# Small elementwise work moved from VectorE to GpSimd, and the weight loads of the gate and up matmuls placed elsewhere, in a state-space layer with an FFN

### Which function is being tuned?

```python
def _layernorm(x, axis=-1, eps=1e-5): ...

# recurrent branch, xn = _layernorm(x), x is (16, 2048, 1024)
xp = xn @ in_proj_w.T + in_proj_b            # 1024 -> 4096
x1, x2 = jnp.split(xp, 2, axis=-1)           # 2048 channels each
u = silu(conv1d_depthwise(x1, conv_w, 4 taps, causal) + conv_b)
dt = jnp.exp(log_dt); A = jnp.exp(A_log)     # 16 states per channel
dA = jnp.exp(dt[:, None] * A); dB = dt[:, None] * B_param
def step(h, u_t):                            # 2048 steps
    h = dA * h + dB * u_t[..., None]
    return h, jnp.einsum('bdn,dn->bd', h, C_param)
s = (ys * silu(x2)) @ out_proj_w.T + out_proj_b

# FFN branch, integer weights scaled by 1/127, hidden size 3072
h = silu(xn @ wg.T) * (xn @ wu.T)
g = silu(h @ wd.T)
out = x + s * g
```

### Which lines change?

Three kinds of small operations go from VectorE's queue to GpSimd's, and signal on a new semaphore `sg`: the product of gate and up (`ev_hm`, 128x1024), the four diagonals of the convolution (`ev_cdiag`, 128x128) and the diagonal of each state (`ev_dg`, 128x128), which gets a wait for the release of its buffer. The first product of a state now waits for its diagonal and for its scan. `emit_f1` is split into a load and its matmuls. In each tile the loads are issued ahead of the input projection's loads and behind states 5 and 11, the matmuls behind states 1, 6 and 12; before, load and matmuls stood together ahead of state 0 (behind the input projection's loads) and behind states 6 and 12. In the second half two loads are issued first, and then one behind each unit's matmuls.

```diff
@@ -33,7 +33,7 @@
 RACE_CHECK = True
 
 ENGS = ("sync", "gpsimd", "vector", "scalar", "tensor")
-SEMS = ("q0", "qx0", "qx1", "qx2", "qx3", "qxg", "qxg2", "qxp", "qs",
+SEMS = ("sg", "q0", "qx0", "qx1", "qx2", "qx3", "qxg", "qxg2", "qxp", "qs",
         "qsx0",
         "qip0", "qip1", "qf0", "qf1", "qe0", "qe1", "qd0", "qd1",
         "sv", "ss", "st")
@@ -392,27 +392,34 @@
                 mh, sl = pending_hm.pop(0)
                 wh = [("ss", ev_mm_evac[(mh, 1, 1)])] + \
                     ([h_guard[0]] if mh == 0 else [])
-                ev_hm[mh] = op("vector",
+                ev_hm[mh] = op("gpsimd",
                                (lambda mh, sl: lambda e: e.tensor_tensor(
                                    bfa[:, 8192 + 1024 * mh:8192 + 1024 * (mh + 1)],
                                    s_sb[:, 2048 * sl:2048 * sl + 1024],
                                    s_sb[:, 2048 * sl + 1024:2048 * sl + 2048],
                                    ALU.mult))(mh, sl),
-                               waits=wh, inc="sv")
+                               waits=wh, inc="sg")
                 ev_hm_prev[0] = ev_hm[mh]
 
-        def emit_f1(u, cb, count):
-            for _ in range(count):
-                flush_hm()
-                if f1_idx[0] >= len(f1_units):
-                    return
-                mh, hi = f1_units[f1_idx[0]]
-                f1_idx[0] += 1
+        f1_pending = []
+
+        def emit_f1_load(u):
+            if f1_idx[0] >= len(f1_units):
+                return
+            mh, hi = f1_units[f1_idx[0]]
+            f1_idx[0] += 1
+            wnm, act = (("wgr", AF.Silu) if hi == 0 else ("wur", AF.Identity))
+            h = ws_f1.emit(dr[wnm][mh], extra_load_waits=f1_load_extra[0])
+            f1_load_extra[0] = []
+            f1_pending.append((mh, hi, act, h))
+
+        def emit_f1_mms(u, cb):
+            flush_hm()
+            if not f1_pending:
+                return
+            mh, hi, act, (slot, ts, ev_t, wst) = f1_pending.pop(0)
+            if True:
                 sl = mh % 2
-                wnm, act = (("wgr", AF.Silu) if hi == 0 else ("wur", AF.Identity))
-                slot, ts, ev_t, wst = ws_f1.emit(
-                    dr[wnm][mh], extra_load_waits=f1_load_extra[0])
-                f1_load_extra[0] = []
                 lastm = None
                 for p in range(2):
                     idx, fr = rot.acquire()
@@ -422,7 +429,7 @@
                         if k == 0:
                             w = [fr, (ts, ev_t)]
                             if p == 0 and hi == 0:
-                                w.append(("sv", ev_hm[mh - 2] if mh >= 2
+                                w.append(("sg", ev_hm[mh - 2] if mh >= 2
                                           else ev_hm_prev[0]))
                             if p == 0:
                                 w.append(("ss", ev_xnt_done))
@@ -518,12 +525,12 @@
                 w = []
                 if kk == 0:
                     w = [("st", ev_convmm.get(i - 1, 0)), ("sv", ev_halo)]
-                ev_cdiag[i] = op("vector",
+                ev_cdiag[i] = op("gpsimd",
                                  (lambda i, kk: lambda e: e.tensor_scalar_mul(
                                      bfb[:, 2052 + 128 * kk:2052 + 128 * (kk + 1)],
                                      sb["idbs"][:],
                                      sb["convws"][:, 4 * i + kk:4 * i + kk + 1]))(i, kk),
-                                 waits=w, inc="sv")
+                                 waits=w, inc="sg")
             uslot = bfb[:, 4096 + 2048 * (i % 2):4096 + 2048 * (i % 2) + 2048]
             ev_usl = 0
             for p in range(NPC):
@@ -533,7 +540,7 @@
                 for kk in range(4):
                     w = []
                     if kk == 0:
-                        w = [fr, ("sv", ev_cdiag[i]),
+                        w = [fr, ("sg", ev_cdiag[i]),
                              ("ss", ev_x1evac[(i, p)])]
                     lastc = op("tensor",
                                (lambda p, kk, psm: lambda e: e.matmul(
@@ -557,9 +564,9 @@
         emit_conv(0)
         for i in range(NI):
             uslot = bfb[:, 4096 + 2048 * (i % 2):4096 + 2048 * (i % 2) + 2048]
+            emit_f1_load(u)
             if i + 1 < NI:
                 emit_ip_slabs(i + 1)
-            emit_f1(u, 0, 1)
             for n in range(NST):
                 hs = bfb[:, 10240 + 2048 * (n % 2):10240 + 2048 * (n % 2) + 2048]
                 dg = bfb[:, 2564 + 128 * (n % 2):2564 + 128 * (n % 2) + 128]
@@ -577,16 +584,16 @@
                                      waits=[("ss", ev_usilu[i]),
                                             ("st", ev_hfree)],
                                      inc="sv")
-                ev_dg = op("vector",
+                ev_dg = op("gpsimd",
                            (lambda i, n, dg: lambda e: e.tensor_scalar_mul(
                                dg, sb["idbs"][:],
                                sb["cbt"][:, 16 * i + n:16 * i + n + 1]))(i, n, dg),
-                           inc="sv")
+                           waits=[("st", ev_hfree)], inc="sg")
                 lastd = None
                 for pc in range(NPC):
                     w = []
                     if pc == 0:
-                        w = [("sv", ev_dg)]
+                        w = [("sg", ev_dg), ("sv", ev_scan[(i, n)])]
                         if n == 0:
                             w.append(("sv", ev_gate.get(i - 1, 0)))
                     lastd = op("tensor",
@@ -596,12 +603,14 @@
                                    start=(n == 0), stop=(n == NST - 1)))(n, pc, dg, hs),
                                waits=w, inc="st" if pc == NPC - 1 else None)
                 ev_dmm[(i, n)] = lastd
+                if n in (1, 6, 12):
+                    emit_f1_mms(u, 0)
+                if n in (5, 11):
+                    emit_f1_load(u)
                 if n % 2 == 1 and n <= 11 and i + 1 < NI:
                     emit_ip_piece(i + 1, n // 2)
                 if n == 9 and i + 1 < NI:
                     emit_conv(i + 1)
-                if n in (6, 12):
-                    emit_f1(u, 0, 1)
             xgs = bfb[:, 16640:18688]
             sx2 = SX2_SLOT[i % 2]
             ev_gate[i] = op("vector",
@@ -635,7 +644,9 @@
                 emit_ip_piece(i + 1, 6)
                 emit_ip_piece(i + 1, 7)
 
-        emit_f1(u, 0, 99)
+        while f1_pending:
+            emit_f1_mms(u, 0)
+        flush_hm()
         ev_b_end_v = ev_gate[NI - 1]
         ev_xg_all0 = val("qsx0")
 
@@ -646,7 +657,12 @@
                 h_guard[0] = ("st", ev_f2_mm_last)
                 f1_load_extra[0] = []
                 g_guard[0] = ("sv", ev_g_done_v)
-                emit_f1(u, 1, 99)
+                emit_f1_load(u)
+                emit_f1_load(u)
+                while f1_pending or f1_idx[0] < len(f1_units):
+                    emit_f1_mms(u, 1)
+                    emit_f1_load(u)
+                flush_hm()
             ev_f1_all_hm = ev_hm_prev[0]
 
...
                                           waits=[("st", lastm),
-                                                 ("sv", ev_f1_all_hm)], inc="ss")
+                                                 ("sg", ev_f1_all_hm)], inc="ss")
                     rot.release(idx, "ss", ev_sevac[(m, p)])
                 ws_e.consumed(slot, lastm)
             ev_e_end = ev_sevac[(7, 1)]
...
                                 w.append(("sv", ev_g_done_v))
-                                w.append(("sv", ev_hm_prev[0]))
+                                w.append(("sg", ev_hm_prev[0]))
                         lastm = op("tensor",
                                    (lambda wst, k, p, psm: lambda e: e.matmul(
                                        psm[:, :], wst[:, 128 * k:128 * (k + 1)],
```

### What did one profiled run look like?

How to read it: one execution, slowest core, us unless ns; L and a number is a source line. 1 busy time by engine, 2 the same in 40 slices (tenths; PEclk the granted TensorE clock), 3 DMA queues, 4 the chain that set the end, 5 groups by cost and what they waited for, 6 DMA issues and landing times.

```text
span 4141.2 us, 31742 instructions; the slowest of 8 cores (4111.9 to 4141.2 us)
## 1 busy us (share of the span) xinstructions
PE 2778.1 (67%) x10544; PEld 1103.9 (27%) x10752; DVE 2580.9 (62%) x1507; ACT 774.1 (19%) x1159; POOL 169.9 (4%) x324
## 2 busy tenths in 40 slices
PE   2666666666666568788726666666666666677886
PEld 1222222222222123233312222222222222232333
DVE  2889888999889901000128999889988999010001
ACT  6111111111111111232161111111111111112311
POOL 0000000000000000010000000000000000000100
PEclk9878778778778789899958788778777886899998
DMA  3111011010111152634231110110101110526433
GB/s 92 28 21 21 18 23 29 18 21 18 31 21 21 21 132 51 165 59 72 48 128 26 20 21 18 29 23 18 21 18 31 20 21 21 132 52 170 64 69 79
DMA packets 84537, 195.52 MB, mean 47 GB/s; under 512 B 10272, under 2 KB 27040, under 8 KB 84384
## 3 DMA queue, kind: packets, MB, share of 16 engines
q0 software_dynamic: 46080, 109.07, 16.1%
q1 hardware_dynamic: 38304, 84.40, 6.1%
HBM read 268.93 MB, written 33.55 MB: 73 GB/s over the span
## 4 chain that ended last, share of the span: by engine, by line
PE 38%; issue 28%; DVE 20%; DMA 9%; ACT 3%; SPq 1%; POOL 0%; DVEq 0%; ACTq 0%; POOLq 0%
DVE bfb L573 16%; PE ps_a L430 6%; PE ps_y L593 5%; PE ps_a L479 4%; PE ps_a L780 4%; PE ps_b L430 4%; DMA bfa<-wgr 4%; PE ps_b L780 4%; DMA bfa<-wur 3%; PE ps_b L683 2%; PE ps_a L683 2%; DVE bfb L581 2%; PE ps_b L479 2%; PE ps_a L539 1%; PE ps_b L539 1%
## 5 line engine op out<-in xcount | busy, mean ns | idle before, releaser
L573 DVE TENSOR_TENSOR_SCAN bfb<-aa,bfb 128x2048 bf16<-128x2048 f32 x512 | 2261.8, 4418 | 242.9 <-PE ps_y L593 196.5
L593 PE MATMUL ps_y<-bfb 128*128 128x512 bf16 x2004 | 658.0, 462 | 734.2 <-DVE bfb L581 722.2
L430 PE MATMUL ps_a<-xnt,bfa 128*128 128x512 bf16 x1504 | 448.6, 448 | 271.5 <-DMA bfa<-wgr 143.2
L593 PEld LDWEIGHTS ps_y<-bfb 128*128 128x128 bf16 x2048 | 195.8, 107 | 1133.9 <-issue 1022.6
L723 DVE TENSOR_TENSOR bfb<-f32a,s_sb 128x1024 bf16<-128x1024 f32 x32 | 39.2, 1225 | 609.1 <-ACT f32a L789 609.1
L430 PE MATMUL ps_b<-xnt,bfa 128*128 128x512 bf16 x1506 | 388.2, 401 | 2.1 <-ACT s_sb L443 0.4
L479 PE MATMUL ps_a<-xnt,bfa 128*128 128x512 bf16 x1000 | 356.6, 516 | 8.3 <-ACT xnt L363 3.5
L396 DVE TENSOR_TENSOR bfa<-s_sb 128x1024 bf16<-128x1024 bf16 x96 | 66.0, 688 | 420.8 <-ACT s_sb L443 420.8
L430 PEld LDWEIGHTS ps_a<-xnt,bfa 128*128 128x128 bf16 x1536 | 162.9, 110 | 529.8 <-issue 416.6
L479 PE MATMUL ps_b<-xnt,bfa 128*128 128x512 bf16 x1008 | 285.1, 430 | 1.4 <-issue 0.7
L443 ACT ACTIVATE s_sb<-ps_a,cnss 128x512 bf16<-128x512 f32 x192 | 131.9, 687 | 770.8 <-PE ps_a L430 769.4
(11 more groups left out here) (54 smaller groups left out, 1485.0 us busy)
## 6 DMA issues: line engine op xcount, KB each, us to landing
f32a<-x SPq DMA_DIRECT2D x64, 512.0 KB, 7.5
bfa<-wgr POOLq DMA_DIRECT2D x96, 256.0 KB, 3.7
bfa<-wur POOLq DMA_DIRECT2D x96, 256.0 KB, 4.2
bfb<-wdr POOLq DMA_DIRECT2D x32, 768.0 KB, 6.8
bfa<-winr POOLq DMA_DIRECT2D x64, 256.0 KB, 3.6
xg_spill<-bfb SPq DMA_DIRECT2D x32, 512.0 KB, 2.6
bfa<-woutr POOLq DMA_DIRECT2D x32, 512.0 KB, 5.4
bfb<-xg_spill SPq DMA_DIRECT2D x128, 128.0 KB, 5.3
```

The lines of the kernel that those rows point to most:

```text
L430: (lambda wst, k, cb, p, psm: lambda e: e.matmul(psm[:, :], wst[:, 128 * k:128 * (k + 1)], xnt[:, 2048 * k + 1024 * cb + 512 * p: 2048 * k ...
L573: (lambda i, n, hs, uslot: lambda e: e.tensor_tensor_scan(hs, sb["aa"][:, 16 * i + n:16 * i + n + 1].broadcast_to([128, T]), uslot, 0.0, A ...
L593: (lambda n, pc, dg, hs: lambda e: e.matmul(ps["y"][:, 512 * pc:512 * (pc + 1)], dg, hs[:, 512 * pc:512 * (pc + 1)], start=(n == 0), stop= ...
```

### What were the times without the change?

| | before |
|---|---|
| time, median of 2 runs | 4149.03 us (4147.83 to 4150.22) |
| the profiled execution's own time | 4142.74 us |
| its span, slowest core | 4141.2 us (the cores: 4111.9 to 4141.2) |
| TensorE busy | 2778.1 us (67%) |
| VectorE busy | 2580.9 us (62%) |
| ScalarE busy | 774.1 us (19%) |
| GpSimd busy | 169.9 us (4%) |
| mean granted TensorE clock, slowest core | 0.832 of full speed |

### Faster or slower?

New time over old: 1.0638, so slower.

The change makes the kernel slower by 6.4%: the ratio to before is 1.0638, 95% interval 1.0619 to 1.0658, which is about 4414 us for the 4149 us of before; the runs behind it took 4402.52 to 4413.42 us. The profiled execution took 4406.24 us, with a span of 4404.7 us (the cores: 4389.0 to 4404.7).

What follows compares the result with a forecast made beforehand. VectorE was taken to set the pace in the scan stage, its scans filling 2262 of 4141 us. Gains of 314 us against GpSimd costs of 461 us made it 147 us slower, about 4296 us, range 3840 to 4450.

Steps and rivals of the forecast that it cites:

- Early loads: Scan stage, first scans of each channel tile: loading gate weights earlier ends TensorE's wait, returning some 185 of 196.5 us.
- VectorE's freed slots: Scan stage: VectorE saves 75 us for 512 state diagonals, 21 us for convolution diagonals, 33 us for 48 products.
- State diagonals: Scan stage: 512 diagonals on GpSimd each hold the next scan 0.46 us, costing 235 us; VectorE's slots return 75 us.
- Convolution diagonals: Scan stage: 128 on GpSimd hold scans 0.5 us each, 64 us; late convolution stalls 3 us per tile, 96 us.
- Products: Scan stage, first half: 48 gate-up products on GpSimd hold scans 1.4 us each, 66 us; VectorE's slots return 33 us.
- the second half's products: Second half: gate-up products on GpSimd run beside matmuls and cost little; no size given.
- The rival: Scan stage: scans and GpSimd don't hold each other up, about 3840 us; chance 0.35 for faster by over 2%.

### Why was the prediction right in direction, and where its sizes were off?

**The main cause.** VectorE's scan and a GpSimd operation that reads SBUF didn't run side by side: of the 397 state diagonals that started under a scan, 393 end 0.40 us behind the end of a scan, and all 46 products that did so end 1.91 us behind one. GpSimd so gets through about one operation for each scan, and the change gives it, per tile of 16 scans, 16 state diagonals, 4 convolution diagonals and 1.5 products. Whatever stands in its queue ahead of a diagonal makes that diagonal late, then TensorE's products, then a scan. The number that shows it: with memsets of the same outputs in the same queue places, waits and signals, which read nothing, the ratio to before was 0.9418 instead of 1.0638, about 3908 instead of 4414 us; four memsets took 0.63 us inside a scan, where four diagonals took 10.06 us or more.

**The direction and the mechanism were right, the direction partly by luck.** The prediction forecast 4296 us in a range of 3840 to 4450 us, a loss of 147 us, on the assumption that GpSimd's operations wait for the running scan and then hold the next one. Measured were about 4414 us by the ratio, a loss of 265 us, and 4406.24 us in the profiled execution. The assumption rested on no row of the kernel before. The sum came out on the slow side because of its largest cost, 235 us for state diagonals that hold scans up by 0.46 us each. Measured was 0.11 us each, 56 us; with that, the same sum has 282 us of cost against 314 us of gain, and forecasts a faster kernel, about 4117 us. What in fact made it slower were terms that the sum had too small: operations late in the queue.

The Trainium skill, "SBUF — State Buffer", section "Who interferes with whom", says that a VectorE instruction with two SBUF inputs contends with a GpSimd instruction that reads SBUF and not with one that only writes it; the traces agree on both, with diagonals of mostly 4.46 us under scans, 0.60 us beside an idle VectorE, and memsets of 0.20 us under scans.

**Early loads: right.** The prediction said that gate and up weights loaded earlier would end a wait ahead of each tile's third scan and return 185 us. With all operations on VectorE and only the loads and matmuls moved, the kernel took about 3975 us, 174 us less than before (149 to 212 us by the interval). The distance of the third scan to the second fell from 9.96 to 4.74 us.

**VectorE's freed slots: over half of it showed.** The prediction said that VectorE, rid of the small operations, would save 129 us. With memsets on GpSimd the three shortest runs took 3897 to 3908 us, about 74 us less than with the loads alone. In the scan stage it was more: a tile took 76.0 us instead of 79.0, 96 us for 32 tiles. Scans that follow each other directly come every 4.32 us instead of 4.48, but the places where TensorE sets the pace lengthen (scans 11 to 12: 5.50 to 5.86 us; 3 to 4: 4.73 to 5.11), and outside the scan stage some 20 us go, mostly in waits for the output projection's weights. The prediction counted 0.65 us for a tile's four convolution diagonals where its row has 0.73 us; scans 9 and 10 came 0.61 us closer when they left VectorE, so that cost it nothing.

**State diagonals, 235 us less the 75 us of their slots: four times too large.** With the state diagonals alone on GpSimd the kernel took 4012.02 us in a single run, 37 us more than with the loads alone and not 160, though each diagonal lasted 4339 ns. A diagonal held the next scan up by 4.44 - 4.33 = 0.11 us. A GpSimd operation that is the only one for its scan is nearly free.

**Convolution diagonals, 64 us for holding and 96 us of stall, less 21 us of slots: too small.** Taking them back to VectorE took the changed kernel from 4406.24 to 4171.10 us, 235 us and not 139. The prediction had the way of it right: they wait for scan boundaries, the convolution comes late, and TensorE's queue puts the products of state 10 behind the convolution. What was mis-sized is the stall, put at 3 us per tile: between scans 11 and 12 it is 7.4 us. Alone on GpSimd the same four diagonals cost 7 us (3982.11 us), since no state diagonal kept them from running early.

**Products, 66 us for the first half less 33 us of slots: much too small.** Taking them back to VectorE took the changed kernel from 4406.24 to 4194.58 us, 212 us and not 33. The forecast had 1.4 us of holding each; 1.8 us was measured (85 us more scan time for 48 products). What it left out is the diagonal behind the product, which is late by a scan: in every second tile, scan 9 starts 8.9 us after scan 8 instead of 4.4. It also said that the second half's products, which run beside matmuls, cost little. But the last one stands in the queue ahead of the output projection's weight loads. Outside the scan stages the changed kernel took 1512.9 us, and 1475.2 us with the products back; 19 us of these 38 are TensorE's wait for those weights, 25.2 instead of 6.5 us.

The costs of the three kinds don't add up, because they share one queue. On top of the state diagonals the products alone cost 159 us and the convolution diagonals alone about 180; each, added last, costs 212 and 235 us. In all the move cost about 435 us from the loads alone, where the forecast had 461 - 129 = 332: less holding, more lateness. The rival, that scans and GpSimd don't disturb each other, is ruled out by where GpSimd's operations end. The granted TensorE clock of the slowest core fell too, from 0.832 to 0.809; its part isn't separated here, but the waits that grew end with GpSimd's diagonals. The output projection's wait for `xg_spill` also grew, from 39.9 to 54.2 us (38.5 us with memsets, 45.8 us with the state diagonals alone); no run isolates why.

### What carries over to other kernels?

Before operations are moved to GpSimd from beside a VectorE that runs scans or other long two-input instructions back to back (only the scan was measured here), count them: about one GpSimd operation that reads SBUF fits to each, and a count above that (21.5 for 16 here) turns into waits of whoever needs the last in the queue. What is needed late and depends on nothing may do better at the head of that queue than behind operations that wait: alone on GpSimd, the four convolution diagonals ran early and cost 7 us; no run tried this in the whole change. Weight loads that share the queue wait with it. When one change holds two ideas, time each alone: here the new places of loads and matmuls took 4.3% off and the move put 11% back on.

### What did the runs show of the hardware?

- A 128x128 bf16 `tensor_scalar` takes 0.60 us on GpSimd beside an idle VectorE; started under a scan it ends 0.40 us behind the scan's end (4339 ns on average for 512 of them, with one for each scan). A memset of the same size takes 0.20 us in either case. A 128x1024 bf16 product of two tiles takes 2.13 us alone and 5.98 us under a scan. The Trainium skill, "GPSIMD Engine Reference", section "2.1 Instruction dispatch", gives about 2.5 cycles per element as the floor of a two-input operation; at its 1.2 GHz (section "1. Specifications") an estimate for 1024 elements is 2.13 us, and the trace agrees.
- The wait is lopsided. The scan was held up only 0.11 us by a diagonal that takes 0.60 us alone, and 1.8 us by a product that takes 2.13 us. The same page on SBUF in the Trainium skill, section "SBUF: two separate sides", says that whichever of the two starts first gets the pair of SBUF ports that they share for its whole instruction, and the other fully blocks; that fits GpSimd's side in these traces, but VectorE's side was blocked for less than GpSimd's recorded duration, and the measurement decides. No run shows why.
- With GpSimd's diagonals under them, eight scans in a row keep 4.44 us each, less than the 4.48 us with a 0.23 us diagonal between them on VectorE.
